# Rescheduling TensorE's small products inside the step of a fused two-layer attention kernel

**Profiler page.** How to read it: one execution, slowest core, us unless ns; L and a number is a source line. 1 busy time by engine, 2 the same in 40 slices (tenths; PEclk the granted TensorE clock), 3 DMA queues, 4 the chain that set the end, 5 groups by cost and what they waited for, 6 DMA issues and landing times.

```text
span 1146.9 us, 26039 instructions
## 1 busy us (share of the span) xinstructions
PE 958.1 (84%) x8388; PEld 648.9 (57%) x8388; DVE 1000.3 (87%) x3205; ACT 754.2 (66%) x1690; POOL 730.7 (64%) x1106
## 2 busy tenths in 40 slices
PE   5557798889888988889888988898888988888773
PEld 2324565665656666566656666565656666555542
DVE  3889999999999999999999999999999999994443
ACT  1655677686867767686867767686776767675631
POOL 2646564675776767676776767676776767665321
PEclk9779899999999999999999999999999999999975
DMA  6410100101010100101010000101010000000000
GB/s 214 130 60 6 31 19 15 33 15 38 15 34 18 35 5 15 37 14 38 15 34 18 26 14 14 38 15 38 14 35 18 22 18 15 22 15 21 9 1 7
DMA packets 25984, 33.84 MB, mean 30 GB/s; under 512 B 3539, under 2 KB 23291, under 8 KB 25851
## 3 DMA queue, kind: packets, MB, share of 16 engines
q1 hardware_dynamic: 25850, 32.18, 9.1%
HBM read 22.98 MB, written 1.64 MB: 21 GB/s over the span
## 4 chain that ended last, share of the span: by engine, by line
PE 54%; DVE 17%; ACT 16%; issue 9%; POOL 3%; DMA 0%; SPq 0%; ACTq 0%; DVEq 0%; another core or an unknown queue 0%; POOLq 0%
PE PA L457 14%; PE PB L457 11%; PE TB L504 9%; PE S L457 8%; DVE V L1149 7%; DVE R L1170 6%; PE S0a L457 4%; PE C L457 3%; PE S0b L457 3%; ACT PT L785 3%; ACT E L932 2%; ACT E L957 2%; ACT XE L894 2%; ACT ER L816 2%; PE PA L527 2%
## 5 line engine op out<-in xcount | busy, mean ns | idle before, releaser
L1170 DVE MATCH_REPLACE8 R<-V,R 128x361 f32<-128x361 f32 (+1 forms) x624 | 318.4, 516 | 0.0
L1149 DVE MAX8 V<-R 128x8 f32<-128x361 f32 (+1 forms) x624 | 300.2, 518 | 3.0
L1253 POOL TENSOR_TENSOR WT<-E,ER 128x361 f32<-128x361 f32 (+1 forms) x208 | 198.6, 960 | 120.9 <-ACT ER L816 120.0
L785 ACT ACTIVATE PT<-TB 128x384 f32<-128x384 f32 (+1 forms) x416 | 198.4, 477 | 94.0 <-PE TB L504 92.9
L457 PE MATMUL S<-K,QB 128*128 128x361 f32 (+1 forms) x424 | 163.5, 474 | 3.6 <-POOL QB L1227 3.6
L1079 DVE TENSOR_REDUCE nb<-S 128x1 f32<-128x361 f32 (+1 forms) x196 | 101.5, 518 | 64.7 <-PE S L457 64.6
L504 PE MATMUL TB<-ident_sb,WT 128*128 128x128 f32 (+1 forms) x624 | 105.1, 278 | 26.4 <-POOL WT L1253 25.5
L504 PE MATMUL TB<-ident_sb,E 128*128 128x128 f32 (+1 forms) x624 | 106.0, 279 | 25.3 <-ACT E L957 18.0
L816 ACT ACTIVATE ER<-R,nb 128x361 f32<-128x361 f32 (+1 forms) x208 | 123.0, 595 | 2.7 <-DVE R L1170 2.7
L957 ACT ACTIVATE E<-S,nb 128x361 f32<-128x361 f32 (+1 forms) x196 | 109.9, 561 | 13.3 <-DVE nb L1079 13.3
L457 PE MATMUL S0a<-K,QB 64*128 64x361 f32 (+1 forms) x216 | 96.1, 526 | 10.8 <-ACT E L932 10.1
(11 more groups left out here) (170 smaller groups left out, 2155.9 us busy)
## 6 DMA issues: line engine op xcount, KB each, us to landing
ctxT<-in_ctxT SPq DMA_DIRECT2D x32, 361.0 KB, 3.2
KS<-KP SPq DMA_DIRECT2D x32, 180.5 KB, 2.2
PT<-in_w_up SPq DMA_DIRECT2D x4, 704.0 KB, 6.0
PT<-in_w_down SPq DMA_DIRECT2D x8, 256.0 KB, 3.9
Xin<-in_x SPq DMA_DIRECT2D x16, 100.0 KB
QR<-QR SPq DMA_DIRECT2D x32, 50.0 KB, 1.8
out<-X SPq DMA_DIRECT2D x16, 100.0 KB
PT<-in_w_down SPq DMA_DIRECT2D x8, 96.0 KB, 4.2
```

Of the source, the lines that this page charges most:

```text
L785: last = nc.scalar.activation(dst, src, func if bias is None else ACT.Identity, **({} if bias is None else {"bias": bias}))
L1149: ins = nc.vector.max(out=V8[0:n, q, r, :], in_=src)
L1170: ins = nc.vector.match_replace(out=r_of(t)[0:n, :], in_to_replace=V8[0:n, q, r, :], in_values=src, imm_value=GONE)
L1253: nc.gpsimd.tensor_tensor(WT[q][0:n, 0:KEYS], E[ebuf(b, t)][0:n, :], ER[q][0:n, :], ALU.subtract).then_inc(w0_ready, 1)
```

**Starting point.**

| | before |
|---|---|
| median of 3 runs | 1146.64 us |
| profiled execution | 1149.11 us |
| its span | 1146.9 us |
| TensorE matmul busy | 958.1 us (84%) |
| VectorE busy | 1000.3 us (87%) |
| ScalarE busy | 754.2 us (66%) |
| GpSimd busy | 730.7 us (64%) |
| chain that ended last: TensorE, VectorE, ScalarE | 54%, 17%, 16% |

**Reference program.**

```python
# layer 0: attention over the 32 best keys of each (head, token), 16 heads of 16
scores = einsum('bhsd,bhnd->bhsn', Q, K) / SCALE
topk_scores, topk_indices = top_k(scores, 32)
context = einsum('bhsk,bhskd->bhsd', softmax(topk_scores), V[topk_indices])
x = x + context @ Wo.T + bo
# experts: 8 routed (2 chosen by sigmoid scores, hidden 352, squared relu) and a shared one
# layer 1: attention over all keys with rotary positions; then y = quantise(xn) @ quantise(w).T + bias
```

**Modification.** Small products move to other ticks; none is added or dropped. In tick 5 the value chunk v1_0 now stands in front of cx0T, the transpose of the first attention's context, which moves from bank A to bank B. The value chunk v0_2 moves from tick 8 to tick 7, in front of the transpose cx1T. The key half k0b goes from tick 13 to 21 and the value chunk v1_2 from 14 to 23. The transposed expert inputs xeT0 and xeT1 go from ticks 15 and 16 to 14 and 15; the five expert products up0 to up4, which stood at the start of tick 16 and behind the weighted sums of ticks 16 to 19, now stand behind the transposes of ticks 14 to 18, still ahead of the scores S of the tick. On GpSimd the rounding to the grid starts at tick 17 and not 18, the third layer norm at 23 and not 24, and the sum that ends the rotated keys K1 at 25 and not 17. ScalarE's reads follow their products.

```diff
-        plan_a += [("k1a", 1), ("cx0T", 1), ("v1_1", 1), ("v1_0", 1), ("cx1T", 3), ("k0a", -1), ("xn1T", 1), ("sh_up", 1), ("v0_1", -1), ("q0", -1),
-                   ("k0b", -1), ("xeT0", 1)]
-        plan_a += [(f"up{x}", 1) for x in range(len(UPS))] + [("xn2T", 1), ("q1", 1)]
-        plan_b += [("k1b", 1), ("v0_0", -1), ("out0", 1), ("out1", 3), ("v0_2", -1), ("gate", 1), ("xn0T", -1), ("v1_2", 1), ("xeT1", 1),
-                   ("moe", 1), ("xqT", 3), ("ff", 3)]
+        plan_a += [("k1a", 1), ("v1_0", 1), ("v1_1", 1), ("cx1T", 3), ("k0a", -1), ("xn1T", 1), ("sh_up", 1), ("v0_1", -1), ("q0", -1),
+                   ("xeT0", 1)]
+        plan_a += [(f"up{x}", 1) for x in range(len(UPS))] + [("k0b", -1), ("xn2T", 1), ("q1", 1)]
+        plan_b += [("k1b", 1), ("v0_0", -1), ("cx0T", 1), ("out0", 1), ("v0_2", -1), ("out1", 3), ("gate", 1), ("xn0T", -1), ("xeT1", 1),
+                   ("moe", 1), ("v1_2", 1), ("xqT", 3), ("ff", 3)]
...
-        GRID = {18: range(0, 3), 19: range(3, 5), 20: range(5, 7), 22: range(7, 10)}
-        FIRST_UP = 16
+        GRID = {17: range(0, 3), 18: range(3, 5), 19: range(5, 7), 21: range(7, 10)}
+        FIRST_UP = 15
...
                     if k == 5:
+                        values(A, PA, st, "v1_0", "wv1", 0, ctxT1).then_inc(A.full, 1)
                         pe.wait_ge(cx0_ready, mid.n(1, 1))
-                        transposed(A, PA, st, "cx0T", CX0[:, :, :].rearrange("p h d -> p (h d)"))
+                        transposed(B, PB, st, "cx0T", CX0[:, :, :].rearrange("p h d -> p (h d)"))
                     if k == 6:
-                        A.wait_read(pe, st, "cx0T")
+                        B.wait_read(pe, st, "cx0T")
...
-                    if k == 7:
-                        values(A, PA, st, "v1_0", "wv1", 0, ctxT1).then_inc(A.full, 1)
...
+                if prep and k == 7:
+                    values(B, PB, st, "v0_2", "wv0", 2, ctxT).then_inc(B.full, 1)
...
                     if k == 8:
                         keys(A, PA, st, "k0a", "wk0", 0, ctxT).then_inc(A.full, 1)
-                        values(B, PB, st, "v0_2", "wv0", 2, ctxT).then_inc(B.full, 1)
-                    if k == 13:
+                    if k == 21:
                         keys(A, PA, st, "k0b", "wk0", 1, ctxT).then_inc(A.full, 1)
...
-                    if k in (15, 16):
-                        half = k - 15
+                    if k in (14, 15):
+                        half = k - 14
...
-                    if k == 14:
-                        values(B, PB, st, "v1_2", "wv1", 2, ctxT1).then_inc(B.full, 1)
...
+                    if k == 23:
+                        values(B, PB, st, "v1_2", "wv1", 2, ctxT1).then_inc(B.full, 1)
...
-                                A.wait_read(pe, st, "k0b")
+                                A.wait_read(pe, st, "k0a")
                                 scores0(prep, (0, 1))
...
-                    if mid and k == FIRST_UP:
-                        expert_up(st, 0)
                     work(st, k)
                     if k % 2 == 0 and k not in (LAST_AT, 4):
                         weighted0(st, k)
-                    if mid and FIRST_UP <= k < FIRST_UP + len(UPS) - 1:
-                        expert_up(st, k - FIRST_UP + 1)
...
                     if k % 2 == 1:
                         weighted1(st, k)
+                    if mid and 0 <= k - FIRST_UP + 1 < len(UPS):
+                        expert_up(st, k - FIRST_UP + 1)
...
-                        if k == 17:
+                        if k == 25:
                             wait(gp, s1_full, mid.n(NT, -NT))
...
-                        if k == 24:
+                        if k == 23:
                             layer_norm(mid, X2[mid.par][:, :], 2)
...
-                        if k == 18 and att0:
+                        if k == 17 and att0:
                             gp.wait_ge(binade_ready, tail.n(1, 1))
```

More of the change, by code:

```diff
@@ L847, in work @@
                     if k == 5:
-                        read_tokens(A, PA, st, "cx0T", CXT0, bv0)
+                        read_values(A, PA, st, "v1_0", V1[mid.par], 0)
+                        read_tokens(B, PB, st, "cx0T", CXT0, bv0)
                     if k == 6:
                         read_values(A, PA, st, "v1_1", V1[mid.par], 1)
-                    if k == 7:
-                        read_values(A, PA, st, "v1_0", V1[mid.par], 0)
                     if k == 9:
@@ L865, in work @@
                     nc.scalar.activation(CT1[:, :, :].rearrange("p q n -> p (q n)"), C1[:, 0:NQ * TOK], ACT.Copy).then_inc(ct1_ready, 1)
+                if prep and k == 7:
+                    read_values(B, PB, st, "v0_2", V0[prep.par], 2)
                 if tail and k == 7:
@@ L870, in work @@
                         read(A, st, "k0a", [(K0[prep.par][:, 0, :], PA[:, 0:KEYS], bk0[:, 0:1])])
-                        read_values(B, PB, st, "v0_2", V0[prep.par], 2)
-                    if k == 13:
+                    if k == 21:
                         read(A, st, "k0b", [(K0[prep.par][:, 1, :], PA[:, 0:KEYS], bk0[:, 1:2])])
@@ L895, in work @@
                         last.then_inc(xe0_ready, 1)
-                    if FIRST_UP <= k < FIRST_UP + len(UPS) - 1:
-                        hidden_units(st, k - FIRST_UP + 1)
-                    if k == FIRST_UP + 3:
+                    if FIRST_UP < k < FIRST_UP + len(UPS):
+                        hidden_units(st, k - FIRST_UP)
+                    if k == FIRST_UP + 4:
                         square(st, len(UPS) - 2)
-                    if k == FIRST_UP + 4:
+                    if k == FIRST_UP + 5:
                         square(st, len(UPS) - 1)
```

**Outcome.** Change in run time: +0.63%.

The changed kernel takes 1155.33 us (median of 22 runs, 1148.14 to 1159.08), the kernel before 1147.71 us (22 runs, 1143.48 to 1150.86). The ratio is 1.0063 with a 95% interval of 1.0049 to 1.0078: slower by 0.6%.

The account below looks back on a forecast made before the run. VectorE was taken to bound the steady part, waiting only for TensorE's second-attention scores. Gains 0.4 + 0.7 + 0.2 = 1.3 us a step, less 0.3, gave 1.0, times 16 steps 16 us: 1131 us, range 1115 to 1148 (8 in 10).

Parts of the forecast that it names:

- 1.0 us, times 16 steps: Whole kernel: net gain of 1.0 us in every step, times 16 steps, 16 us, so 1131 us.
- VectorE's waits for the second attention's scores: VectorE's steady part: almost its only gaps, 39.3 us between 150 and 950 us, 3.2 us a step, the reordering's ceiling.
- at tick 11, where the prediction had 0.4: VectorE's 0.63 us gap at tick 11 should mostly close as value or key pieces move: 0.4 us a step.
- The waits at ticks 17 and 19: VectorE's gaps there, 1.32 us, shrink by 0.7 as the four-expert transpose and fifth product leave the intervals beside them.
- The 0.3 us charged for the product ahead of the scores of tick 14: Tick 14: a loss of 0.3 us a step, estimated as half the gap at tick 11.
- At tick 27: Gap of 0.44 us closes by perhaps 0.2: earlier grid and norm free TensorE's transposes, the moved value chunk fills one wait.
- The case named for a slower kernel: Pieces pile up in ticks 24 to 27, tick 14's product delays scores fully: 0.5 us a step more, 1155 us; slower 0.20.

**Why the prediction was wrong.**

The prediction was 1131 us, by 1.0 us less in each of 16 steps. The kernel took 1155.3 us, 7.6 us more than before.

**The main cause: the first step with experts ran at a lower granted clock of TensorE, 0.72, 0.77 and 0.66 in the 10 us windows from 100 to 130 us where it had been 1.00.** While the pipeline fills, TensorE has no second attention to do, and the moved pieces were what kept it at work between waits. In the changed kernel it stood idle for 2.02 and 0.92 us between 101.6 and 104.9 us, and its granted clock went from 1.00 (100 to 104 us) to 0.50 (108 to 112 us). The twelve matmuls of the shared expert took 2.86 us where they had taken 1.56, and the step 64.4 us where it had taken 55.8. With twenty useless products in front of the waits, and the new order kept, the clock stayed at 1.00, the twelve matmuls took 1.56 us and the step 55.5 us. The kernel then took 1149.0 us, 6.3 less than the changed one, though TensorE had more to do.

**Which pieces.** With the old order in the steps up to the first with experts, and the new one in all others, the kernel took 1144.8 us. With only the value chunks and the first context's transpose old there, it took 1151.4 us; with only experts, key half, late value chunk and GpSimd old, 1149.9 us. Moving value chunks forward costs 2.6 us ahead of this step, in the order and not by the clock, and leaves nothing for TensorE ahead of the second norm; moving the key half and the other value chunk behind the experts leaves nothing while ScalarE prepares the experts' inputs. With all four of these pieces old there, and only experts and GpSimd new, the clock held at 1.00 from 100 to 128 us and the kernel took 1147.1 us.

**The step that failed: "1.0 us, times 16 steps".** The prediction took one step of the middle and multiplied it, and it had no term for TensorE's clock while the pipeline fills. Twelve steps behave like that step. The filling lost 11.8 us (2.6 up to tick 4 of the first step with experts, 8.5 from there to the next tick 4, 0.7 in the step behind), against 7.0 us gained in the twelve. The profile page of the kernel before had the warning in it: its row of granted clocks reads 7 to 9 tenths in the first slices and 9 in the middle.

**The size for a step was 0.58 us and not 1.0, and only half of it came from the waits for scores.** In the twelve middle steps VectorE's waits for the second attention's scores fell from 38.1 to 34.7 us, 0.28 us a step. In one middle step, counting from the reciprocal that VectorE takes in tick 4 (532.64 us before, 541.46 after), the row maximum of tick 11 started at 18.13 us before (550.77) and 17.42 after (558.88); that of tick 17 at 33.39 (566.03) and 31.90 (573.36); that of tick 19 at 38.38 (571.02) and 36.82 (578.28). So 0.71 us were won at tick 11, where the prediction had 0.4. The waits at ticks 17 and 19 gave 0.34, where it had 0.7. The 0.3 us charged for the product ahead of the scores of tick 14 were not paid: the wait at tick 15, 0.30 us before, was gone, which won 0.20. By tick 19 that makes 1.25 us of the 1.56.

**The other 0.31 us were luck.** They come from VectorE's small product in the quantiser's scale, between ticks 11 and 13, of which the prediction knew nothing. Before, it ran while GpSimd multiplied weights (WT): it took 0.29 to 0.48 us in the twelve steps and each time ended 0.02 or 0.03 us after GpSimd did. In the changed kernel it starts 0.06 to 0.08 us ahead of that product and takes 0.14 or 0.15 us. Over twelve steps that is 3.6 of the 7.0 us. No run moves this instruction alone; it is read from the traces.

**At tick 27 the prediction had the sign wrong.** It gave 0.2 us there to the earlier norm and grid and the late value chunk. VectorE's wait for scores at tick 27 grew from 0.44 to 1.46 us, which takes back 1.0 of the 1.56 us. In the changed kernel GpSimd has the third norm (2.0 us) ahead of the query masks and of the weights WT; those began at 590.52 us, after ScalarE's part (ER) for the first of them had been ready since 589.04. TensorE waited 0.71 us for them and reached the scores late. No run isolates this in the middle steps; it is read from the trace.

**What held.** VectorE's waits for the second attention's scores were most of its idle time in the middle (38.1 of 43.2 us in twelve steps), and ticks 11 and 17 did improve. The case named for a slower kernel, pieces piled up in the short ticks 24 to 27 and a late product in tick 14, happened in part, but it only took back 1 us of the 1.6 won in a step, and tick 14 cost nothing; the loss came from elsewhere. That this case was priced at 1155 us and the kernel took 1155.3 is luck.

**What is left open.** The old order in the steps up to the first with experts was expected to give 1140 us and gave 1144.8. Its profiled execution, 1148.4 us, shows one dip of the granted clock in each of three middle steps; these take 65.6 us where the other nine take 64.2 to 64.4. Of the six profiled kernels with the new order in the middle, four have two or three such steps and two have none; the two with the old order there have none. So the new order can lose the clock in the middle too. Whether a hole in TensorE's work goes with it there, and which, was not tried, nor why it happens in some of these profiles only. Which wait makes the 2.6 us ahead of the first step with experts was not tried either.

**What to carry to other kernels.**

Pieces that looked like clutter in the full pipeline made the difference to TensorE's clock while this one filled: from 100 to 128 us the granted clock was 1.00 in every window with the value chunks, k0b and v1_2 in their old places, and fell to 0.50 in a window of 4 us with only the value chunks new (104 to 108 us) or only the value chunks old (116 to 120 us). Before moving such work, read the granted clock and TensorE's waits in the first steps too, not in a middle step alone. A gain for each step is multiplied by the steps that are like the one it was read from. A shorter step in one trace may also come from an instruction that nobody meant to change (here 0.31 of 0.58 us), so compare the busy time of each group, and not the waits alone. An order chosen by step, old while the pipeline fills and new behind it, kept part of the gain here: 1144.8 us against 1147.9.

**What the runs showed of the hardware.**

In the run with only the value chunks' places old in the first steps, TensorE waited 0.35, 0.79, 0.59 and 1.02 us between 111 and 116 us and was busy 1.84 of the 4 us from 112 us; the granted clock was 1.00 in the 4 us before these, 0.84 in them and 0.50 in the 4 us behind them. With k0b and v1_2 in their old places as well, it waited 1.20 and 1.53 us ahead of 110.96 and 115.93 us and was busy 2.36 of the 4 us from 112 us, and the granted clock was 1.00 in all three windows. In these two runs, then, the length of a single wait does not tell whether the clock fell. The kernel before waited 0.75 and 0.52 us ahead of 102.21 and 103.28 us, at 1.00.

With the new order in the middle, ten full steps with a dip of the granted clock, in four profiled kernels, took 65.5 to 65.8 us, and the steps without one 64.2 to 64.4: 1.3 to 1.4 us more with a dip.

VectorE's product of 100x8 in the quantiser's scale took 0.14 or 0.15 us when it started just ahead of GpSimd's product of weights, and up to 0.48 us when it started behind it, ending with it in all twelve middle steps. In one middle step, the MAX8 pair just ahead of it took 0.96 us in both kernels, with GpSimd at work on weights beside it both times. No run isolates it.

The time of the changed kernel follows its clock from run to run. Of its 22 executions the two with a mean granted clock of 0.959 took 1148.1 and 1148.4 us, and the eight with 0.946 or 0.947 took 1154.8 to 1159.1 us. In the kernel before it hardly does: five executions at 0.960 took 1142.9 to 1150.2 us.

A faster kernel may have the lower mean clock: with the old order in the first steps the ten runs had a median of 0.954 and took 1144.8 us, while 31 runs of the kernel before had 0.963 and took 1147.9 us. The mean alone does not rank two kernels.
